# First layer: norm, gate and shared layer of all four token groups as one stage, on tokens kept in SBUF

**Trace summary.** The page is one execution under the profiler, slowest core; times in us unless marked ns, Lnnn a source line. Parts: engine busy times, 40 slices in busy tenths (PEclk is TensorE's granted clock), DMA queues, the critical chain, the costliest instruction groups (busy, mean ns, idle before and its releaser), DMA issues.

```text
span 3636.2 us, 51803 instructions
## 1 busy us (share of the span) xinstructions
PE 2694.0 (74%) x20337; PEld 1873.8 (52%) x20408; DVE 1761.6 (48%) x4630; ACT 1184.0 (33%) x2077; POOL 470.1 (13%) x484
## 2 busy tenths in 40 slices
PE   5492776557678878876878797688879868888768
PEld 3381554446435555544656564455546445665445
DVE  3534544442575346545542665554356555432542
ACT  2023554212243125224233442432325234233243
POOL 0171111026031002101100120110003010100000
PEclk9596888769879689988879899897989989799879
DMA  2250000135100010100001000000000000000000
GB/s 95 94 147 10 6 6 15 39 113 122 41 28 9 1 38 1 35 1 1 2 1 36 6 29 7 1 2 1 25 18 18 18 1 2 2 2 5 1 1 4
DMA packets 48596, 89.29 MB, mean 25 GB/s; under 512 B 4161, under 2 KB 36929, under 8 KB 47809
## 3 DMA queue, kind: packets, MB, share of 16 engines
q1 hardware_dynamic: 37104, 77.27, 6.3%
q0 software_dynamic: 11264, 8.92, 1.7%
HBM read 75.42 MB, written 12.32 MB: 24 GB/s over the span
## 4 chain that ended last, share of the span: by engine, by line
PE 56%; DVE 18%; issue 9%; ACT 7%; DMA 6%; POOL 3%; POOLq 1%; SPq 1%; DVEq 1%; ACTq 0%; another core or an unknown queue 0%
PE bank L536 10%; PE bank L523 10%; DMA between<-x_out 3%; PE bank L525 3%; PE bank L466 2%; PE bank L2380 1%; ACT arena L1586 1%; DMA between<-arena,route_index 1%; PE bank L1136 1%; POOL between L2115 1%; PE bank L3148 1%; PE bank L469 1%; PE bank L1497 1%; PE bank L3112 1%; PE bank L3130 1%
## 5 line engine op out<-in xcount | busy, mean ns | idle before, releaser
L536 PEld LDWEIGHTS bank<-weights_page,arena 128*128 128x128 f32 x2176 | 289.7, 195 | 153.6 <-issue 118.3
L457 POOL TENSOR_TENSOR arena<-arena,weights_sb 128x4 f32<-128x4 f32 x64 | 64.6, 1009 | 2013.7 <-DVE arena L443 1767.8
L536 PE MATMUL bank<-weights_page,arena 128*128 128x128 f32 x2176 | 293.1, 279 | 17.8 <-ACT arena L561 13.9
L523 PE MATMUL bank<-nT_beside,weights_page 128*128 128x512 f32 x512 | 277.7, 629 | 5.4 <-DVE arena L660 4.3
L561 ACT ACTIVATE arena<-bank,weights_sb 128x512 f32<-128x512 f32 x288 | 195.6, 686 | 235.5 <-PE bank L523 235.3
L466 PE MATMUL bank<-ident_bf 128*128 128x256 bf16 x912 | 148.5, 338 | 163.1 <-SPq L122 148.0
L466 PEld LDWEIGHTS bank<-ident_bf 128*128 128x128 bf16 x912 | 107.8, 121 | 199.4 <-issue 169.5
L582 DVE SCALAR_TENSOR_TENSOR arena<-bank,weights_sb,arena 128x512 f32<-128x512 f32 x128 | 96.1, 750 | 171.8 <-ACT arena L566 171.8
L536 PEld LDWEIGHTS bank<-arena 128*128 128x128 f32 x1024 | 132.6, 191 | 68.2 <-issue 49.8
L707 DVE SCALAR_TENSOR_TENSOR x_second<-bank,arena,x_second 128x128 f32<-128x128 f32 x256 | 72.0, 344 | 194.7 <-PE bank L536 192.0
L475 ACT COPY nT<-bank 128x512 f32<-128x512 f32 x44 | 25.7, 585 | 431.3 <-PE bank L469 431.3
(11 more groups left out here) (546 smaller groups left out, 5888.4 us busy)
## 6 DMA issues: line engine op xcount, KB each, us to landing
arena<-L_experts SPq DMA_DIRECT2D x32, 768.0 KB, 4.6
arena<-weights_L1f SPq DMA_DIRECT2D x32, 768.0 KB, 4.6
x_next<-between SPq DMA_DIRECT2D x18, 256.0 KB, 2.9
weights_sb<-weights_resident SPq DMA_DIRECT2D x7, 619.5 KB, 7.9
weights_page<-weights_L3f SPq DMA_DIRECT2D x4, 1024.0 KB, 9.0
between<-x_out SPq DMA_DIRECT2D x12, 256.0 KB, 2.4
n_and_scores<-arena SPq DMA_DIRECT2D x8, 288.0 KB, 2.4
weights_page<-weights_first SPq DMA_DIRECT2D x3, 727.5 KB, 9.5
```

What stands on the lines that cost most here:

```text
L523: ins = nc.tensor.matmul(k.bank[u % 2][:, :], self.first(u), self.src[:, :], start=True, stop=True)
L536: ins = nc.tensor.matmul(out, self.h[u % 2][:, t * P:(t + 1) * P], self.down(u), start=(i == 0 and t == 0), stop=last and not self.extra, ...
```

**Old kernel.**

| | us |
|---|---|
| time, median of 3 runs | 3642.04 (3637.27 to 3648.66) |
| time of the profiled execution | 3638.03 |
| span of the profiled execution | 3636.2 |

**Computes.**

```python
def _layernorm(x, axis=-1, eps=1e-05):
    m = jnp.mean(x, axis=axis, keepdims=True)
    v = jnp.var(x, axis=axis, keepdims=True)
    return (x - m) / jnp.sqrt(v + eps)
...
x = L0_attn_x
x = x + 0.5 * _L0_ffn_ref(_layernorm(x, axis=-1), L0_ffn_gate_w, L0_ffn_Wg, L0_ffn_Wu, L0_ffn_Wd, L0_ffn_Sg, L0_ffn_Su, L0_ffn_Sd)
x = x + _L0_attn_ref(_layernorm(x, axis=-1), L0_attn_Wq, L0_attn_Wk, L0_attn_Wv, L0_attn_Wo)
x = x + 0.5 * _L0_ffn_ref(_layernorm(x, axis=-1), L0_ffn_gate_w, L0_ffn_Wg, L0_ffn_Wu, L0_ffn_Wd, L0_ffn_Sg, L0_ffn_Su, L0_ffn_Sd)
...
```

```python
# _L0_ffn_ref: hidden_states are the normed tokens
C = int(T * F_C / E)                                   # 256
logits = flat_x @ gate_w.T
scores = jax.nn.softmax(logits, axis=-1).T
topk_weight, topk_idx = jax.lax.top_k(scores, C)
xg = flat_x[topk_idx]
g = jnp.einsum('ecd,eid->eci', xg, Wg)
u = jnp.einsum('ecd,eid->eci', xg, Wu)
h = jax.nn.gelu(g, approximate=False) * u
eo = jnp.einsum('eci,edi->ecd', h, Wd)
eo = eo * topk_weight[..., None]
flat_out = jnp.zeros_like(flat_x).at[topk_idx.reshape(-1)].add(eo.reshape(-1, d))
out = flat_out.reshape(b, s, d)
sg = hidden_states @ Sg.T
su = hidden_states @ Su.T
shared = jax.nn.gelu(sg, approximate=False) * su @ Sd.T
return out + shared
```

**Patch.** The four groups' tokens stay in the last 2048 columns of the arena (`tokens`), loaded once by `load_tokens`. `RouteShared` is one stage without a loop: VectorE makes all norms and then the products of the shared layer, TensorE runs the turns, gate and shared layer of the groups interleaved, and the softmax of all four groups is made at once behind the last product. The normed rows of all groups go out in one transfer and each group's tokens in one; their completion is waited for behind `Lists`. The attention copies its group from `tokens` and adds its result there; the second routed layer loads nothing. One of the three DRAM buffers between the passes goes. The loads of the resident weights are issued ahead of the first token loads.

```diff
--- before.py
+++ after.py
@@ -38,6 +38,8 @@
 ARENA = 20800
 BESIDE_AT = 15488
 PROJECT_END = 17120
+TOKENS_AT = 18752
+ROWS_AT = 8448
 PAGE = 8192
 STAGE_SEMS = 72
 
@@ -1738,15 +1740,18 @@
 class L0Attn:
 
 
-    def __init__(self, kit):
-        self.k = kit
+    def __init__(self, kit, tokens):
+        self.k, self.tokens = kit, tokens
         mem = Arena(kit)
         self.norm = Norm(kit, mem, kit.x, 1e-5)
         self.heads = Heads(kit, mem, 16, "L0a_", False, self.deliver)
 
+    def mine(self):
+        return self.tokens[:, bass.ds(self.group, 1)].rearrange("p o t d -> p (o t) d")
+
     def deliver(self, y):
         k = self.k
-        k.nc.vector.tensor_tensor(k.x[:, :, :], k.x[:, :, :], y, ALU.add)
+        k.nc.vector.tensor_tensor(self.mine(), k.x[:, :, :], y, ALU.add)
 
     def tensor(self, pe):
         self.norm.tensor(pe, self.k.bank[7])
@@ -1758,6 +1763,8 @@
         self.heads.scalar(act)
 
     def vector(self, dve):
+        k = self.k
+        k.own["dve"].step(k.nc.vector.tensor_copy(k.x[:, :, :], self.mine()))
         self.norm.vector(dve)
         self.heads.vector(dve)
 
@@ -1768,14 +1775,17 @@
     def sync(self, sp):
         pass
 
-    def run(self, eng, name, method, src, dst, *_):
-        stream = Stream(self.k, src, dst)
-        stream.begin(eng, name)
+    def run(self, eng, name, method, src):
+        k = self.k
+        if name == "sp":
+            load_tokens(k, eng, self.tokens, src)
+            for g in range(GROUPS):
+                eng.wait_ge(k.sem(f"tokens_in{g}"), 16)
+        k.end(eng, name)
         with eng.Fori(0, GROUPS) as g:
+            self.group = g
             method(self)(eng)
-            self.k.end(eng, name)
-            stream.swap(eng, name, g)
-        stream.finish(eng, name)
+            k.end(eng, name)
 
 
 PLACED = [4 * (p % 4) + p // 4 for p in range(16)]
@@ -1823,69 +1833,174 @@
 class RouteShared:
 
 
-    def __init__(self, kit, keep):
-        self.k, self.sc = kit, keep
+    def __init__(self, kit, keep, tokens):
+        self.k, self.sc, self.tokens = kit, keep, tokens
         mem = Arena(kit)
...
+        mem.at = ROWS_AT
+        self.rows = mem(GROUPS, T, NEXT)
+        self.z, self.p = mem(GROUPS * T, NE), mem(GROUPS * T, NE)
+        self.mx, self.sum, self.rec = [mem(GROUPS * T) for _ in range(3)]
+        self.nT = [kit.nT, mem(GT)]
+        self.a, self.h = [[mem(GT) for _ in range(2)] for _ in range(2)]
+        self.stats, self.mv = mem(GROUPS, T, 6), mem(GROUPS, T, 2)
+        self.var, self.rstd = mem(GROUPS, T), mem(GROUPS, T)
+
+    def tensor(self, pe):
+        k, nc, b = self.k, self.k.nc, self.k.bank
+
+        def turn(g):
+            for t in range(T):
+                pe.wait_ge(k.sem("route_n"), g * T + t + 1)
+                ins = nc.tensor.transpose(b[7][:, t * P:(t + 1) * P], self.rows[:, g, t, 0:D], k.w("ident"))
+            ins.then_inc(k.sem("route_turned"), 1)
+
+        def logits(g):
+            for t in range(T):
+                c = (g * T + t) * NE
+                ins = nc.tensor.matmul(b[6][:, c:c + NE], self.nT[g % 2][:, t * P:(t + 1) * P], k.w("L0f_gate"),
+                                       start=(g == 0 and t == 0), stop=True, skip_group_check=True)
+            ins.then_inc(k.sem("logits"), 1)
+
+        def up(u):
+            g, i = divmod(u, 2)
+            if i == 0:
+                pe.wait_ge(k.sem("route_nT"), g + 1)
+            if u >= 2:
+                pe.wait_ge(k.sem("shared_h"), u - 1)
+            nc.tensor.matmul(b[i][:, :], k.row("L0f_Sg", i * P, (i + 1) * P), self.nT[g % 2][:, :],
+                             start=True, stop=True)
+            nc.tensor.matmul(b[2 + i][:, :], k.row("L0f_Su", i * P, (i + 1) * P), self.nT[g % 2][:, :],
+                             start=True, stop=True).then_inc(k.sem("shared_up"), 1)
+
+        def down(u):
+            g, i = divmod(u, 2)
+            pe.wait_ge(k.sem("shared_h"), u + 1)
+            if i == 0 and g >= 2:
+                pe.wait_ge(k.sem("shared_used"), g - 1)
+            for t in range(T):
+                ins = nc.tensor.matmul(b[4 + g % 2][:, t * D:(t + 1) * D], self.h[i][:, t * P:(t + 1) * P],
+                                       k.row("L0f_Sd", i * P, (i + 1) * P), start=(i == 0 and t == 0), stop=(i == 1),
+                                       skip_group_check=True)
+            ins.then_inc(k.sem("shared_down"), 1)
+
+        for _ in range(24):
+            nc.tensor.matmul(b[7][:, 0:2 * P], k.identb[:, 0:P], k.identb[:, 0:2 * P], start=True, stop=True)
+        turn(0)
+        up(0)
+        for g in range(GROUPS):
+            logits(g)
+            up(2 * g + 1)
+            if g + 1 < GROUPS:
+                turn(g + 1)
+            down(2 * g)
+            if g + 1 < GROUPS:
+                up(2 * g + 2)
+            down(2 * g + 1)
+
+    def scalar(self, act):
+        k, nc, b = self.k, self.k.nc, self.k.bank
+
+        def keep(g):
+            act.wait_ge(k.sem("route_turned"), g + 1)
+            nc.scalar.copy(self.nT[g % 2][:, :], b[7][:, :]).then_inc(k.sem("route_nT"), 1)
+
+        keep(0)
+        for u in range(2 * GROUPS):
+            act.wait_ge(k.sem("shared_up"), u + 1)
+            if u >= 2:
+                act.wait_ge(k.sem("shared_h"), u - 1)
+            nc.scalar.activation(self.a[u % 2], b[u % 2][:, :], ACT.Gelu).then_inc(k.sem("shared_a"), 1)
+            if u % 2 == 1 and u // 2 + 1 < GROUPS:
+                keep(u // 2 + 1)
         act.wait_ge(k.sem("logits_shifted"), 1)
         nc.scalar.activation(self.p, self.z, ACT.Exp).then_inc(k.sem("router_exp"), 1)
...
+
+    def vector(self, dve, loaded):
+        k, nc, b, own = self.k, self.k.nc, self.k.bank, self.k.own["dve"]
+
+        def spread(g):
+            if loaded:
+                dve.wait_ge(k.sem(f"tokens_in{g}"), 16)
+            for t in range(T):
+                own.did(nc.vector.bn_stats(self.stats[:, g, t, :], self.tokens[:, g, t, :]))
+            own.wait()
+            for t in range(T):
+                own.did(nc.vector.bn_aggr(self.mv[:, g, t, :], self.stats[:, g, t, :]))
+            own.wait()
+            nc.vector.tensor_scalar(self.var[:, g, :], self.mv[:, g, :, 1], 1e-5, None, ALU.add)\
+                .then_inc(k.sem("route_var"), 1)
+
+        def normed(g):
+            dve.wait_ge(k.sem("route_rstd"), g + 1)
+            for t in range(T):
+                nc.vector.tensor_scalar(self.rows[:, g, t, 0:D], self.tokens[:, g, t, :], self.mv[:, g, t, 0:1],
+                                        self.rstd[:, g, t:t + 1], ALU.subtract, ALU.mult)\
+                    .then_inc(k.sem("route_n"), 1)
+
+        def take(g):
+            dve.wait_ge(k.sem("shared_down"), 2 * (g + 1))
+            nc.vector.scalar_tensor_tensor(self.tokens[:, g], b[4 + g % 2][:, :].rearrange("p (t d) -> p t d", t=T), 0.5,
+                                           self.tokens[:, g], ALU.mult, ALU.add).then_inc(k.sem("shared_used"), 1)
+
+        spread(0)
+        for g in range(GROUPS):
+            if g + 1 < GROUPS:
+                spread(g + 1)
+            normed(g)
+        for u in range(2 * GROUPS):
+            dve.wait_ge(k.sem("shared_a"), u + 1)
+            if u >= 2:
+                dve.wait_ge(k.sem("shared_down"), u - 1)
+            nc.vector.tensor_tensor(self.h[u % 2], b[2 + u % 2][:, :], self.a[u % 2], ALU.mult)\
+                .then_inc(k.sem("shared_h"), 1)
+            if u % 2 == 1 and u >= 3:
+                take(u // 2 - 1)
+        n = GROUPS * T
+        lg = b[6][:, 0:n * NE].rearrange("p (t e) -> p t e", t=n)
+        dve.wait_ge(k.sem("logits"), GROUPS)
         own.step(nc.vector.tensor_reduce(self.mx, lg, AX.X, ALU.max))
-        nc.vector.tensor_tensor(self.z, lg, over(self.mx, P, T, NE), ALU.subtract)\
+        nc.vector.tensor_tensor(self.z, lg, over(self.mx, P, n, NE), ALU.subtract)\
             .then_inc(k.sem("logits_shifted"), 1)
         dve.wait_ge(k.sem("router_exp"), 1)
         own.step(nc.vector.tensor_reduce(self.sum, self.p, AX.X, ALU.add))
         own.step(nc.vector.reciprocal(self.rec, self.sum))
-        nc.vector.tensor_tensor(self.rows[:, :, D:], self.p, over(self.rec, P, T, NE), ALU.mult)\
+        scores = self.sc.rearrange("p g t e -> p (g t) e")
+        own.step(nc.vector.tensor_tensor(scores, self.p, over(self.rec, P, n, NE), ALU.mult))
+        nc.vector.tensor_copy(self.rows.rearrange("p g t c -> p (g t) c")[:, :, D:], scores)\
             .then_inc(k.sem("row_scores"), 1)
...
+        take(GROUPS - 1)
+
+    def gpsimd(self, pool):
+        k, nc = self.k, self.k.nc
+        for g in range(GROUPS):
+            pool.wait_ge(k.sem("route_var"), g + 1)
+            nc.gpsimd.tensor_tensor(self.rstd[:, g, :], self.var[:, g, :], k.row("minus_half", 0, T), ALU.pow)\
+                .then_inc(k.sem("route_rstd"), 1)
+
+    def sync(self, sp, src, dst, n_ext):
         k = self.k
-        sp.wait_ge(k.sem("row_n"), 1)
```

(76 more changed lines are left out.)

**Outcome.** The edit saved 1.2% of the run time.

The changed kernel takes 3593.38 us, median of 4 runs (3585.07 to 3599.71), beside 3639.65 us for the kernel before (3635.36 to 3648.66, 4 runs). The ratio is 0.9877, 95% interval 0.9849 to 0.9904, or 45 us less, 35 to 55. The profiled execution took 3598.44 us, its span is 3596.6 us, the mean granted clock 0.843.

The account below looks back on a forecast made before the run. The prediction took the two routing stages to be held by four groups run one after another, TensorE partly idle. Minus 41 (second stage), minus 15 (first) and minus 2 (attention) sum to minus 58: 3584 us, range 3563 to 3604.

Parts of the forecast that it names:

- The second stage falls by 41 us: Second routing stage of the first layer: with the groups overlapped it takes 40 us instead of 80.7, minus 41.
- TensorE's work behind the norms: Each routing stage: of 32 us of TensorE work behind the warming, about 7 hide under the norms and 25 remain.
- The end, with the last product, softmax and barrier: End of each routing stage: last product, softmax and barrier together add 4 us.
- The norms: Start of each routing stage: VectorE does all four norms before its first product, about 10 us, 11 with GpSimd's first wait.
- The first stage falls by 15 us, as the tokens come 16 us late: First routing stage: weight loads issued ahead delay tokens about 16 us; 16 + 40 = 56 instead of 71.2, minus 15.
- The attention falls by 2 us: Attention: loses a copy and barrier, about 1 us in each of four groups, gains 2 us waiting for tokens: minus 2.
- The long part stays as it is: Rest of the kernel behind the first layer: the forecast sum holds no term for it.
- The strongest way to the slower side: Long rest of the kernel: TensorE's clock granted lower without idle gaps, 71 us, giving 3655 us; slower at all 0.02.

**Why the prediction was right, and where its terms missed.**

**The cause of the outcome.** The kernel is 45 us faster (35 to 55) because the two routing stages of the first layer fell from 71.2 to 55.5 us and from 80.8 to 38.7 us. Overlapping the four groups gives 21 us in each: with the groups one after another again, and the tokens still in SBUF, the stages took 76.6 and 59.7 us. Keeping the tokens in SBUF, with one softmax and one wait for all stores, gives the other 21 us of the second stage in this pair of traces; in a second trace of the kernel before, with 6 us of copies added behind the first layer, that stage took 77.1 us instead of 80.8, which would leave 17. In the first stage the tokens in SBUF give 8 us, by subtraction, and more than that is lost to 14 us of waiting, since the weight loads are now issued ahead of the tokens: with them back behind the stage it took 41.7 us, and the kernel 3578.57 us instead of 3593.38.

**Forecast and measurement.** The forecast was 3584 us, 58 us less, range 3563 to 3604; measured were 3593.38. The first layer's end moved by 60.1 us in the trace, so the sum was right where the change acts. The step that missed is the one outside it: the long part behind was taken as unchanged, at no cost in the sum, and took 20 us more in this pair of traces. Of the first layer's 60 us the medians show 45.

- *The second stage falls by 41 us.* Measured 42.0. Two of its terms missed and nearly cancelled. TensorE's work behind the norms was put at 25 us, from busy times taken at a granted clock of 0.82; the joined stage was granted 0.96, and from the first product of VectorE to the last only 21 us passed, which holds nearly all of that work. That the clock sized this term shows in the kernel with a trip through DRAM put back ahead of the stage: there it was granted 0.84, and TensorE was busy for 34.34 us with the same 168 matmuls, instead of 30.65. The end, with the last product, softmax and barrier, was put at 4 us and took 7.1: behind VectorE's last instruction the chain stands 1.70 us on SyncE's issue of the last store, which comes right behind the issue of the 1152 KB of rows and scores. The norms were put at 10 to 11 us and took 9.9.
- *The first stage falls by 15 us, as the tokens come 16 us late.* Measured 15.8; the first statistics began 16.1 us after the first weight load was issued. The eight loads go through the same queue: SyncE took 8.2 us to issue the four token loads behind them, and they took 11.7 us (median) to land; issued first, it was 2.0 and 3.9 us. The Trainium skill, "DMA: Bandwidth & Descriptors", section "Two DMAs through the same engine are not ordered", says that within one queue of one DMA engine descriptors start in order but are pipelined; the two landing times agree with that.
- *The attention falls by 2 us.* Measured +0.2 with its loads: the four groups took 3.8 us less, but the wait for all four token loads ahead of them, where the kernel before waited for one, took 4.0 us more and not 2. Loads and groups together took 297.6 to 303.9 us in the six traces with this code, so a miss of 2 us in the whole lies within their spread.
- *Not forecast:* the first load of the first pass starts 2.7 us earlier. The change drops one of three DRAM buffers and with it a 512 KB copy ahead of the first weights. Of the runs here those with two buffers began this load at 17.98 to 19.08 us, those with three at 19.71 to 20.68.
- *The long part stays as it is.* Wrong for the pair of profiled executions: 2717.0 us before, 2737.5 after, with the same instructions. The strongest way to the slower side that the forecast named was a lower granted clock in the long part, once the idle gaps of the first layer are gone, for 71 us. The long part did come out slower, by 20 us in this pair, with 0.87 instead of 0.88 granted in two passes of its loop; whether the missing gaps brought it is not shown. With 6 us of added copies ahead of it the long part of the kernel before also ran its loop in 656.6, 662.2 and 658.2 us; the changed kernel with the same copies ran it in 657.2, 662.5 and 658.7; and 62 us of idle TensorE ahead of it did not bring back 655 us in all passes (653.7, 659.2, 662.1). The kernel before alone spread from 3624.27 us (granted clock 0.853) to 3654.88 us (0.841) in 23 executions. So how much of the lower clock the long part meets differs from execution to execution, in both kernels; a single pair of traces can be many microseconds off for it. The Trainium skill, "TensorE: Matmul & The Clock Gate", section "Part 1: The HAM clock gate", says of the activity window that it is free-running and does not reset when a kernel starts. That the same loop met the lower clock for other shares of its time in each trace is compatible with that; no run here shows the window itself.

**What stays open.** The first layer gives 60 us in the traces and the medians 45 (35 to 55). The eight traces, with the long part counted from the end of the first layer and without added copies (us):

| kernel | end of the first layer | long part |
|---|---|---|
| before | 919.1 | 2717 |
| before, 6 us of copies added behind the first layer | 917.0 | 2719 |
| changed, but the groups one after another | 896.0 | 2711 |
| changed | 859.0 | 2738 |
| changed, 6 us of copies added | 858.9 | 2722 |
| changed, 62 us of copies added | 857.6 | 2727 |
| changed, but a trip through DRAM ahead of the second stage | 870.0 | 2725 |
| changed, but the weight loads behind the first stage | 837.1 | 2722 |

The end of the first layer repeats within about 2 us in the kernel before and in the changed one, so the 60 us are firm as far as traces show it, and what the medians lack is to be looked for in the long part. That part took 2711 to 2719 us in the three traces without the overlapped stage and 2722 to 2738 us in the five with it, on average 2716 and 2727. The two sets do not meet, but the gap between them is 2 to 3 us, and the changed kernel alone, with and without added copies, gave 2722 to 2738. The medians point the same way: with the groups one after another the kernel is 24 us faster and its first layer ends 23 us earlier, with the trip through DRAM 41 and 49 us, with the weight loads behind the first stage 65 us (57 to 74) and 82 us. So the overlapped kernels seem to lose some 10 us on average in code that was not touched. It is not shown, and its cause is open: 62 us of idle TensorE ahead of the long part left it at 2727 us, and the changed kernel less that pause stood at 50 us (43 to 57) below the kernel before, which neither restores the 60 nor rules the loss out.

**What to carry to other kernels.**

Where small rounds of a loop each end in a barrier, lay the rounds side by side before making any of them faster: a round's chain (norm, turn, product, activation) was 14.5 us with TensorE busy for three quarters of it, and four rounds overlapped cost 38.7 us instead of 59.7. When a stage is moved to data loaded at once, look at what is issued ahead of that load: a bulk load that nobody needs for over 200 us cost 14 us by standing in front. And before a gain of one per cent is read off two traces, run both kernels often enough to see the spread: here the untouched part alone took 2722 to 2738 us in three traces of the changed kernel that differ only in copies added ahead of it.

**What the runs showed of the hardware that was not expected.**

- The joined second stage was granted a TensorE clock of 0.94 to 0.98 in four traces, and 0.84 where a trip of 10 us through DRAM, without work for TensorE, lay ahead of it. The same work in rounds was granted 0.82 and 0.87 in two traces of the kernel before, and 0.94 with the groups in a row and no copies and swaps between them. TensorE's busy time for the same number of matmuls was 48.40 us at 0.82 and 43.95 us at 0.94.
- The passes of the same loop take 647.7 to 665.9 us over the eight traces. In three of them the second and third pass agree within 0.7 us (655.5 and 655.4; 665.9 and 665.2; 655.2 and 655.4), in the others they differ by 1.1 to 5.8 us.
- SyncE's issue of a 256 KB store took 1.6 to 1.7 us right behind the issue of a 1152 KB one, where 0.37 to 0.39 is usual in the kernel before, and the barrier waits for it.
